# First attention: four products with a repeated column spread the reciprocals, and part of the last keys' VectorE work moves behind the maxima

**Profiler page.** The page is one execution under the profiler, slowest core; times in us unless marked ns, Lnnn a source line. Parts: engine busy times, 40 slices in busy tenths (PEclk is TensorE's granted clock), DMA queues, the critical chain, the costliest instruction groups (busy, mean ns, idle before and its releaser), DMA issues. The chain is left out here.

```text
span 383.1 us, 6217 instructions; the slowest of 8 cores (372.4 to 383.1 us)
## 1 busy us (share of the span) xinstructions
PE 361.6 (94%) x2187; PEld 283.5 (74%) x2187; DVE 239.6 (63%) x525; ACT 196.2 (51%) x644; POOL 137.0 (36%) x170
## 2 busy tenths in 40 slices
PE   8999999977998999889999999999899989999996
PEld 3545546664757867878888888888778879999974
DVE  5556755357316695865966587857656356898600
ACT  2255457825415583775665685757445234575300
POOL 2043567997004363331456283323102041700000
PEclk9999999968599999999999999999999999999999
DMA  7999930000000001800521030100329643000000
GB/s 166 316 230 269 197 64 3 2 0 0 2 2 1 1 2 27 305 0 0 162 115 56 0 105 6 57 0 0 112 64 317 264 151 147 0 2 1 2 22 28
DMA packets 16773, 30.62 MB, mean 80 GB/s; under 512 B 4531, under 2 KB 5171, under 8 KB 16742
## 3 DMA queue, kind: packets, MB, share of 16 engines
q1 hardware_dynamic: 16308, 30.04, 26.3%
q10 hardware_dynamic: 434, 0.18, 0.2%
HBM read 29.75 MB, written 0.46 MB: 79 GB/s over the span
## 5 line engine op out<-in xcount | busy, mean ns | idle before, releaser
L1116 POOL TENSOR_TENSOR a_msq<-a_msq,a_eps 125x4 f32<-125x4 f32 (+1 forms) x32 | 12.2, 381 | 80.7 <-ACT a_squares L1157 80.7
L1118 POOL TENSOR_TENSOR a_root<-a_msq,neg_half 125x4 f32<-125x4 f32 (+1 forms) x32 | 34.6, 1081 | 2.5
L1157 ACT ACTIVATE a_squares<-a_proj 125x128 bf16<-125x128 f32 (+1 forms) x112 | 29.6, 289 | 9.1 <-PE a_proj L1538 9.1
L1355 DVE TENSOR_TENSOR a_probsT_lo<-a_pt,a_probsT_hi 125x336 fp32r<-125x336 f32 x30 | 15.0, 499 | 18.9 <-ACT a_probsT_hi L1188 18.8
L781 PEld LDWEIGHTS a_pt<-ident,a_probs 112*125 112x125 f32 x96 | 16.6, 216 | 12.7 <-ACT a_probs L379 5.0
L1188 ACT ACTIVATE a_probsT_hi<-a_pt 125x336 fp32r<-125x336 f32 x30 | 14.1, 470 | 23.1 <-PE a_m L1538 20.3
L387 ACT ACTIVATE a_probsT<-a_pt 125x336 f32<-125x336 f32 x32 | 14.4, 451 | 21.7 <-PE a_pt L781 21.6
L1324 DVE TENSOR_TENSOR a_kn<-a_proj,a_root 125x512 f32<-125x512 f32 (+1 forms) x28 | 19.3, 688 | 8.9 <-POOL a_root L1118 8.7
L1157 ACT ACTIVATION_READ_ACCUMULATOR a_squares<-a_proj 125x1 f32 (+1 forms) x112 | 24.4, 221 | 0.0
L1179 ACT ACTIVATE a_probs<-a_s,a_nmax 112x375 f32<-112x375 f32 x30 | 17.7, 589 | 5.6 <-DVE a_nmax L1343 5.6
L781 PE MATMUL a_pt<-ident,a_probs 112*125 112x112 f32 x96 | 18.1, 302 | 2.3 <-ACT a_probsT L387 2.1
(11 more groups left out here) (477 smaller groups left out, 1155.9 us busy)
## 6 DMA issues: line engine op xcount, KB each, us to landing
pre_wq_loaded<-in_L_xattn_Wq SPq DMA_DIRECT2D x4, 1024.0 KB, 11.9
a_wo_loaded<-in_L_xattn_Wo SPq DMA_DIRECT2D x4, 1024.0 KB, 7.7
pre_late_w_gate_loaded<-in_L_ffn_W_gate SPq DMA_DIRECT2D x1, 2752.0 KB, 14.3
pre_late_w_up_loaded<-in_L_ffn_W_up SPq DMA_DIRECT2D x1, 2752.0 KB, 20.4
f_w_down_loaded<-in_L_ffn_W_down SPq DMA_DIRECT2D x1, 2560.0 KB, 9.7
pre_wk_loaded<-in_L_xattn_Wk SPq DMA_DIRECT2D x4, 512.0 KB, 9.5
a_wv<-in_L_xattn_Wv SPq DMA_DIRECT2D x4, 512.0 KB, 4.6
a_wq<-in_L_xattn_Wq SPq DMA_DIRECT2D x1, 1024.0 KB, 10.5
```

Source lines behind the costliest of these rows:

```text
L1118: pool.tensor_tensor(root[0:rows, m % 4, :], msq[0:rows, m % 4, :], neg_half[0:rows, :].broadcast_to([rows, G]), ALU.pow).then_inc(roots, 1)
L1157: ins = act.activation(squares[0:rows, m % 4, cols], unit_bank(m)[0:rows, cols], ACT.Square, scale=SCALE, accum_out=msq[0:rows, m % 4, j:j ...
L1355: dve.tensor_tensor(probsT[1][:, :, n % G, :].bitcast(FP32R), pt_bank(n)[0:KR, 0:KT * S].rearrange("p (t s) -> p t s", t=KT), probsT[0][:, ...
```

**Starting point.**

- time, median of 3: 385.05 us (384.79 to 397.45)
- profiled execution: 384.94 us, slowest core's span 383.1 us
- spans of cores 0 to 7: 378.7, 372.4, 373.5, 379.3, 375.9, 383.1, 376.0, 373.4 us
- mean granted clock of cores 0 to 7: 0.981, 1.000, 0.998, 0.981, 0.990, 0.973, 0.990, 0.998
- core 5, busy: TensorE, VectorE, ScalarE, GpSimd: 94%, 63%, 51%, 36%
- core 5, granted clock at 70 to 110 us, in stretches of 5 us: 1.00, 0.93, 0.50, 0.55, 1.00, 0.63, 0.50, 0.84
- core 0, the same: 1.00, 0.78, 0.54, 1.00, 0.99, 0.50, 0.83, 1.00
- core 4, the same: 1.00, 0.80, 0.52, 1.00, 1.00, 1.00, 1.00, 1.00
- core 1, the same: 1.00 in all eight
- core 5, a group's 24 products with 32 columns each (L798), at 78 to 82 us and at 66 us: 1.35 us and 0.78 us

**Reference program.**

```python
k_dca = _ln(kv_dca[:, :, 0], kn_dca_w, kn_dca_b)      # last 16 keys
v_dca = kv_dca[:, :, 1]
...
def _attn(q, k, v):
    s = jnp.einsum('bhqd,bhkd->bhqk', q, k) * SCALE
    p = jax.nn.softmax(s, axis=-1)
    return jnp.einsum('bhqk,bhkd->bhqd', p, v)
...
ctx = _attn(qT, k.transpose(0, 2, 1, 3), v.transpose(0, 2, 1, 3))
ctx_dca = _attn(qT, k_dca.transpose(0, 2, 1, 3), v_dca.transpose(0, 2, 1, 3))
ctx = ctx + DCA_WEIGHT * ctx_dca
return ctx @ Wo + bo
```

**Change tried.**

`r_wide` goes. VectorE makes only the four reciprocals, and TensorE spreads and transposes them at once: for each head of the group, a product of the column `rsum[:, j]`, read 32 times, with the identity, into 32 rows of the place where the transpose stood. VectorE's `last_keys_own` goes one step later, which puts it behind one more maximum and behind the reciprocals of a group. `last_probs` is cut in two: sums and reciprocals stay in step 9 (`last_sums`), the multiplication goes to step 10.

```diff
             def group_sums(i):
 
-                if i == 0:
-                    dve.wait_ge(set_up, MADE)
                 dve.wait_ge(exps, G * i + G)
-                link(dve.reciprocal(rsum[:, :], sums[:, G * i:G * i + G]))
-                dve.tensor_tensor(r_wide[:, :].rearrange("p (j d) -> p j d", j=G), ones[0:S, :].rearrange("p (j d) -> p j d", j=G),
-                                  rsum[:, :].unsqueeze(2).broadcast_to([S, G, HD0]), ALU.mult).then_inc(rsums, 1)
+                dve.reciprocal(rsum[:, :], sums[:, G * i:G * i + G]).then_inc(rsums, 1)
...
+            def last_sums():
+
+                dve.wait_ge(d_by_act, D_EXPS)
+                link(dve.tensor_reduce(dsum[:, :], dexp[:, :].rearrange("p (h k) -> p h k", k=ND), AXX, ALU.add))
+                link.mark(dve.reciprocal(dsum[:, :], dsum[:, :]))
+
             def last_probs():
 
-                dve.wait_ge(d_by_act, D_EXPS)
+                link.wait()
                 heads = dexp[:, :].rearrange("p (h k) -> p h k", k=ND)
-                link(dve.tensor_reduce(dsum[:, :], heads, AXX, ALU.add))
-                link(dve.reciprocal(dsum[:, :], dsum[:, :]))
                 dve.tensor_tensor(heads, heads, dsum[:, :].unsqueeze(2).broadcast_to(d_heads), ALU.mult).then_inc(d_by_dve, 1)
...
-                        if h == 3:
+                        if h == 4:
                             last_keys_own()
                         if h == 6:
                             last_shift()
                         if h == 9:
+                            last_sums()
+                        if h == 10:
                             last_probs()
...
             def group_rT(i, dst):
 
                 pe.wait_ge(rsums, i + 1)
-                return pe.transpose(dst, r_wide[:, :], ident[0:S, 0:S])
+                for j in range(G):
+                    ins = pe.matmul(dst[HD0 * j:HD0 * j + HD0, :], rsum[:, j:j + 1].broadcast_to([S, HD0]), ident[0:S, 0:S], start=True, stop=True)
+                return ins
```

More of the change, by code:

```diff
@@ L165, in phase_attention0 @@
         nmax, sums, rsum = sb("nmax", [S, 4]), sb("sums", [S, HEADS]), sb("rsum", [S, G])
-        r_wide, rT = sb("r_wide", [S, P]), sb("rT", [P, S])
+        rT = sb("rT", [P, S])
         dmax, dsum = sb("dmax", [S, HEADS]), sb("dsum", [S, HEADS])
```

**Effect.** Run time went down by 2.4%.

The changed kernel takes 375.62 us (median of 4 runs, 374.97 to 376.11), the kernel before on the same chip 384.92 us; the ratio is 0.9757, with a 95% interval of 0.9724 to 0.9790. It is faster, by about 9.3 us.

What follows compares the result with a forecast made beforehand. The prediction took TensorE to bound the kernel (94% busy on the slowest core). A one-fall span of 376 us less 2 us net of waits gave 374 us, plus 1.9 us between time and span 376 us; range 370.5 to 383.5.

Steps and rivals of the forecast that it cites:

- The price of some 10 us: Forecast cost of the falls of TensorE's granted clock to the slowest core, more than the waits themselves.
- the waits were worth 2 us net: Forecast gain in the changed stretch from waits taken back, after the added products, estimated under 1 us in all.
- the forecast took back 2.7 us: Waits: 1.7 of 1.99 us at TensorE's first stall, near 77 us, and about 1 us at later groups.
- the second wait: TensorE's stall behind the last probabilities' multiplication (2.83 us under GpSimd's 4.53 us subtraction), expected to stay in part.
- for no fall: Forecast case in which no core's TensorE clock falls: 372 us.
- The case with one fall: First fall gone, one left on the worst core: span 374 us, time 376 us, the forecast taken.

**Why the prediction was right, and where it was wrong.**

The main cause of the gain from 384.9 to 375.6 us: in the kernel before, VectorE's conversion of the last 16 keys stood ahead of a maximum and waited 2.09 us for ScalarE. The maximum came late, the spread of the reciprocals behind it was then held up by GpSimd's cast, and TensorE stood still for 1.98 to 2.00 us on every core. On five of eight cores its granted clock fell from 1.00 (2.4 GHz) to 0.50 (1.2 GHz) behind that wait. Moving that one operation behind the next maximum, and nothing else, gave 374.9 and 375.1 us against 385.0 us of the kernel before beside it (ratio 0.9739). The late maximum, on core 5 of the kernel before, where the conversion took from 76.55 to 77.42 us and ScalarE's exponential waited behind it:

```profile
77.34 0.52 DVE L523 TENSOR_REDUCE a_nmax<-a_s 112x1 f32<-112x359 f32 x1
...
77.89 0.56 ACT L379 ACTIVATE a_probs<-a_s,a_nmax 112x359 f32<-112x359 f32 x1 [1.38 <-DVE a_nmax L523]
```

Below, the stretch is the time from the normalisation of the last keys to the end of the first attention.

- **That the clock, not the waits, was what the slowest core paid for: right.** In the stretch, cores without a fall took 35.9 us before, those with one 40.4 us, the slowest with two 45.1 us. With TensorE's wait filled with thrown-away products and no wait removed, all eight cores took 35.9 us, at a clock of 1.00 there. The price of some 10 us was read from the spans of a core without a fall and the slowest core, 372.4 and 383.1 us; 9.2 us of that lie in the stretch, and the rest is that the slowest core entered it 1.6 us later.
- **That the waits were worth 2 us net: too much.** At full clock the stretch went from 35.9 to 35.2 us, 0.7 us. Both terms were off. For the waits the forecast took back 2.7 us; with the two moves and without the products the stretch takes 33.9 us, so 2.0 us came back. For the products, four in place of one transpose, it estimated 0.1 us each time and under 1 us for all eight groups, from 24 such products in 0.78 us. On core 1, from a score to the next transposes, one group took 1.11 us with them and 0.80 us without; over the eight groups the delay is 0.2 to 0.33 us each and 2.1 us in all, and in the stretch the products take 1.3 us back.
- **That the conversion would still start as early as before, near 76.5 us: wrong.** One step later it started at 77.17 us on the slowest core, behind the start of GpSimd's cast at 76.72 us, and took 1.99 us, where before it started ahead of the cast and took 0.87 us. TensorE did not wait for it: it was no longer ahead of the maximum, and it ended 0.5 us before TensorE's products with it started.
- **That the second wait would leave one fall on the worst core: wrong.** The multiplication of the last probabilities was held 1.57 us and TensorE did not wait for it. No core's clock fell. With the wait filled only at the first place, the second fall was gone as well: before, it came on cores that the first fall had already put out of step, where the multiplication started behind GpSimd's 4.5 us subtraction and was held for 2.8 or 3.5 us.
- **The time, 376 us forecast and 375.6 us measured, is in part luck.** The 376 us rest on one fall being left; for no fall, which is what came, the forecast was 372 us, 3.6 us too low. Waits and products account for 1.3 us of that. Most of the rest is that 372 us started from the core with 372.4 us, which entered the stretch early: the slowest core's 338.0 us outside the stretch and 35.9 us in it make 373.9 us, and less the 0.7 us won they make the 373.2 us that the slowest core took. The case with one fall was priced too low in the same way, as the two cores with 376 us had entered early too: by the same sum, 338.0 + 40.4 - 0.7, an estimated span of 377.7 us and not 374 us.

What held the operations up is seen in a pair of cores of the kernel before. Timeline of core 0, where the multiplication (L598) starts behind GpSimd's subtraction (L334):

```profile
86.65 4.51 POOL L334 TENSOR_TENSOR pre_kq_wq_lo<-pre_wq_loaded,pre_kq_wq_hi 128x2048 fp32r<-128x2048 f32 x1
...
88.17 3.54 DVE L598 TENSOR_TENSOR a_wq<-a_wq,a_dsum 112x512 f32<-112x512 f32 x1
...
91.63 0.52 DVE L523 TENSOR_REDUCE a_nmax<-a_proj 112x1 f32<-112x359 f32 x1
```

and of core 1, where it starts ahead of it:

```profile
87.17 0.84 DVE L598 TENSOR_TENSOR a_wq<-a_wq,a_dsum 112x512 f32<-112x512 f32 x1
...
87.54 4.86 POOL L334 TENSOR_TENSOR pre_kq_wq_lo<-pre_wq_loaded,pre_kq_wq_hi 128x2048 fp32r<-128x2048 f32 x1
```

The same operation took 3.54 us behind and 0.84 us ahead, and GpSimd's took 4.51 us ahead and 4.86 us behind. The Trainium skill, page "SBUF — State Buffer", section "Who interferes with whom", states that a VectorE instruction with two SBUF inputs contends with a GpSimd instruction that reads SBUF, and that the one which comes second is blocked fully. The traces agree under GpSimd's casts and subtractions: the conversion, the spread and the multiplication, which were held, have two SBUF inputs, while the maxima, which read PSUM, took 0.52 us under the same GpSimd operations (as at 77.34 us under the cast). They do not agree under another GpSimd operation with SBUF inputs, a power of 32 x 16 values (core 5 of the kernel before):

```profile
68.22 2.89 POOL L297 TENSOR_TENSOR a_rstd_d<-a_msq_d,neg_half 32x16 f32<-32x16 f32 x1
...
69.79 0.29 DVE L531 TENSOR_TENSOR a_r_wide<-a_ones,a_rsum 112x128 f32<-112x128 f32 x1
```

There the spread took its 0.29 us in the midst of GpSimd's 2.89 us and was not held; what sets this operation apart is not shown.

**What to carry to other kernels.**

Compare the same stretch on all cores before pricing a wait: here, at full clock, removing waits was worth 2.0 us of the stretch (35.9 to 33.9 us), while the five cores whose TensorE clock fell behind a wait of 2 us took 4.5 us or more longer than the three where it held. Compare too when each core enters the stretch: a part of the difference in span can lie ahead of it, as 1.5 us did here. On an engine that takes its work in order, put what waits for another engine behind what TensorE is about to need; that one move was the whole gain here, and the part of the change that looked larger, spreading by products, cost 1.3 us in the stretch. In the one place where the wait was left and filled with products, the clock held.

**What the runs showed that was not expected.**

- The same wait of 1.98 to 2.00 us stood on all eight cores of the kernel before, and the clock fell behind it on five. With the products alone, a wait of 2.64 us was followed by no fall on one core (clock 1.000 over its run) and by falls on others. Later in the kernel before, four cores waited 3.10 us behind the held multiplication; two of them had a second fall and two had none. With the conversion moved alone a wait of 1.6 us was followed by no fall on six cores. So the length of a wait alone does not tell whether the clock falls; what decides was not tried and stays open.
- The conversion of the last keys took 0.87 us where it started 0.26 us ahead of GpSimd's cast, and 2.00 us where it started 0.45 us behind it: in these two cases its place against GpSimd's next operation made more of a difference than its own work. With a start 0.13 us behind the cast's recorded start, in the kernel with the conversion moved alone, it took 0.68 us and the cast 2.56 us instead of 1.89: there the cast was held, so a difference this small in the record does not tell which goes first.
